# A new order of the weight units: the real stream first, real projections between quarters of the imaginary first matrix, whole top units last

## The edit

The units are put in the order W1r, W1i quarter 0, W2r, then (W1i quarter 1, k_r), (W1i quarter 2, q_r), (W1i quarter 3, v_r), then W2i, k_i, q_i, v_i, and the four top units, which are no longer split but multiplied whole, in float32, against x loaded a second time. The buffers `h` and `s_t` hold one stream instead of two, the measurement weights go through the raw slots, and the small works of each stage are placed anew: the real GELUs one unit apart, from the third unit of the imaginary first quarter on, and the imaginary ones inside and behind v_r.

```diff
-UNITS += [("W1i", b, g) for b in range(G) for g in range(G)]
+UNITS += [("W1i", 0, g) for g in range(G)]
 UNITS += [("W2r", n, g) for n in range(N) for g in range(G)]
-UNITS += [("k_r",), ("q_r",)]
+for _b, _name in enumerate(("k_r", "q_r", "v_r")):
+    UNITS += [("W1i", _b + 1, g) for g in range(G)] + [(_name,)]
 UNITS += [("W2i", n, g) for n in range(N) for g in range(G)]
-UNITS += [("k_i",), ("q_i",)] + [("top", 0, g) for g in range(G)] + [("v_r",), ("v_i",)]
+UNITS += [("k_i",), ("q_i",), ("v_i",)] + [("top", 0, g) for g in range(G)]
...
-HOME = {U_OF["o_r",]: 0, U_OF["o_i",]: 1, U_OF["meas_r",]: 2, U_OF["meas_i",]: 3}
+HOME = {U_OF["o_r",]: 0, U_OF["o_i",]: 1}
...
-TURN_BEFORE = {U_OF["W1i", 0, 0] + 4 + 3 * b: [("turn_h_r", b)] for b in range(G)}
-for _b in range(G):
-    TURN_BEFORE[U_OF["W2r", 0, 0] + 4 + 3 * _b] = [("turn_h_i", _b)]
+TURN_BEFORE = {U_OF["W1i", 0, 2] + b: [("turn_h_r", b)] for b in range(G)}
...
+TURN_AFTER = {("v_r", n): ("turn_h_i", n - 1) for n in range(1, N)}
...
 # TensorE
+    def top_unit(g):
+        out = begin(("top", 0)) if g == 0 else bank(m, ("top", 0))
+        wait_loaded(U_OF["top", 0, g])
+        pe.wait_ge(s.x_back, 16 * G)
+        last = whole(out, m.x_back[:, g * D:(g + 1) * D], raw_of(m, U_OF["top", 0, g]), g == 0, False)
+        if g == G - 1:
+            last = add_bias(out, ("top", 0))
+        last.then_inc(s.tensor_done, 1)
...
 # ScalarE
-    gelu_at = {w1_i + 4 + 3 * b: (0, b) for b in range(G)}
-    gelu_at.update({w2_r + 4 + 3 * b: (1, b) for b in range(G)})
+    gelu_at = {U_OF["W1i", 0, 2] + b: (0, b) for b in range(G)}
+    gelu_at.update({U_OF["W2i", 0, b - 2]: (1, b) for b in range(2, G)})
...
-                if name[0] == "k" and n == 0:
-                    encoded_hi(STREAMS.index(name[2]), N - 1)
+                if (name, n) == ("k_i", 0):
+                    encoded_hi(1, N - 1)
+                if name == "v_r" and 1 <= n < N - 1:
+                    gelu(1, n - 1)
+                    hidden_hi(1, n - 1)
...
 # VectorE
-    normalise_at = {w1_i + b: (0, b) for b in range(G)}
-    normalise_at.update({w2_r + b: (1, b) for b in range(G)})
-    hidden_at = {w1_i + 6 + 3 * b: (0, b) for b in range(G)}
-    hidden_at.update({w2_r + 6 + 3 * b: (1, b) for b in range(G)})
+    normalise_at = {U_OF["W1i", 0, b]: (0, b) for b in range(G)}
+    hidden_at = {U_OF["W1i", 0, 3] + b: (0, b) for b in range(G)}
+    hidden_at.update({U_OF["W2i", 0, b - 2]: (1, b) for b in range(2, G)})
...
+        if UNITS[u] == ("v_r",):
+            for b in range(G):
+                normalise(1, b)
...
 # GpSimd's queue: x once more, for the top units
+    pool.wait_ge(s.tensor_done, AT["W2i", N - 1, G - 1])
+    for g in range(G):
+        pool.dma_start(m.x_back[:, g * D:(g + 1) * D], io.x[g]).then_inc(s.x_back, 16)
```

More of the change, by code:

```diff
@@ L52 @@
 U_OF = {unit: u for u, unit in enumerate(UNITS)}
-STORED = {u: u for u in range(len(UNITS))}
+LAST_UNIT = len(UNITS) - 1
+_laid = [("W1" + ri, b, g) for ri in STREAMS for b in range(G) for g in range(G)]
 for _ri in STREAMS:
-    STORED[U_OF["k_" + _ri,]], STORED[U_OF["q_" + _ri,]] = U_OF["q_" + _ri,], U_OF["k_" + _ri,]
-LAST_UNIT = len(UNITS) - 1
+    _laid += [("W2" + _ri, n, g) for n in range(N) for g in range(G)] + [("q_" + _ri,), ("k_" + _ri,)]
+_laid += [("top", 0, g) for g in range(G)] + [("v_r",), ("v_i",), ("int_r", 0), ("int_i", 0), ("o_r",), ("o_i",)]
+_laid += [("int_" + ri, n) for n in range(1, N) for ri in STREAMS] + [("meas_r",), ("meas_i",), ("post",), ("top_z",)]
+STORED = {U_OF[unit]: k for k, unit in enumerate(_laid)}
 def width(u):
     return C * H2 if u == LAST_UNIT else UNIT
-WHOLE = U_OF["int_r", 0]
-HOME = {U_OF["o_r",]: 0, U_OF["o_i",]: 1, U_OF["meas_r",]: 2, U_OF["meas_i",]: 3}
+HOME = {U_OF["o_r",]: 0, U_OF["o_i",]: 1}
 RAW_SLOT, RAW_TURN, RAW_BEFORE, _turn = {}, {}, {}, []
@@ L76 @@
         _turn.append(_u)
-TURN_BEFORE = {U_OF["W1i", 0, 0] + 4 + 3 * b: [("turn_h_r", b)] for b in range(G)}
-for _b in range(G):
-    TURN_BEFORE[U_OF["W2r", 0, 0] + 4 + 3 * _b] = [("turn_h_i", _b)]
+TURN_BEFORE = {U_OF["W1i", 0, 2] + b: [("turn_h_r", b)] for b in range(G)}
+for _n in range(N):
+    TURN_BEFORE.setdefault(U_OF["W2r", _n, G - 1] + 2, []).append(("turn_s_r", _n))
+TURN_BEFORE[U_OF["W2i", 0, 1]] = [("turn_h_i", G - 1)]
 for _n in range(N - 1):
-    TURN_BEFORE.setdefault(U_OF["W2r", _n + 1, 1], []).append(("turn_s_r", _n))
     TURN_BEFORE.setdefault(U_OF["W2i", _n + 1, 1], []).append(("turn_s_i", _n))
+TURN_AFTER = {("v_r", n): ("turn_h_i", n - 1) for n in range(1, N)}
+TURN_AFTER["k_i", 0] = ("turn_s_i", N - 1)
 TASKS = []
@@ L93 @@
             TASKS.append((_unit[0], _n))
-            if _unit[0][0] == "k" and _n == 0:
-                TASKS.append(("turn_s_" + _unit[0][2], N - 1))
-TASKS.insert(len(TASKS) - 1, ("turn_out_r", 0))
+            if (_unit[0], _n) in TURN_AFTER:
+                TASKS.append(TURN_AFTER[_unit[0], _n])
+TASKS.append(("turn_out_r", 0))
 TASKS += [("o_r", 0), ("turn_out_r", 1), ("turn_at_r", 0), ("o_r", 1), ("turn_out_i", 0), ("rr", 0), ("o_i", 0),
@@ L126, in last_task_of @@
     return unit if unit in AT else (unit[0], N - 1)
-HOME_AFTER = {U_OF["o_r",]: ("v_r", N - 1), U_OF["o_i",]: ("v_r", N - 1), U_OF["meas_r",]: ("v_i", N - 1),
-              U_OF["meas_i",]: ("v_i", N - 1)}
+HOME_AFTER = {U_OF["o_r",]: ("v_i", N - 1), U_OF["o_i",]: ("v_i", N - 1)}
 SUM_SLOT = [(U_OF["v_i",] + 1 + k % 3) % HI_SLOTS for k in range(N)]
-SUM_AFTER = [("top", 0, G - 2), ("top", 0, G - 1), ("v_r", N - 1), ("ss", 0)]
+SUM_AFTER = [("W2i", N - 1, G - 1), ("k_i", N - 1), ("q_i", N - 1), ("ss", 0)]
 TURNED_SUM_SLOT = U_OF["v_i",] % HI_SLOTS
@@ L160 @@
         _place(_task, 4 + _task[1])
-    elif _kind in ("q_r", "k_r"):
-        _place(_task, (0, 1, 2)[(_task[1] + N * (_kind == "q_r")) % 3])
+    elif _kind in ("k_r", "q_r", "v_r"):
+        _place(_task, _task[1])
     elif _kind == "turn_columns":
@@ L167 @@
         _next += 1
-SMALL_ORDER = ("k_r", "q_r", "k_i", "q_i", "v_r", "v_i")
+SMALL_ORDER = ("k_r", "q_r", "v_r", "k_i", "q_i", "v_i")
 def small_index(name, n):
@@ L262, in value_of @@
 def value_of(m, ri):
-    return (m.z[:, :] if ri == 0 else m.late[:, 0, :]).rearrange("p (n d) -> p n d", n=N)
+    return (m.late[:, 0, :] if ri == 0 else m.z[:, :]).rearrange("p (n d) -> p n d", n=N)
 def small_result(m, name, n):
@@ L488, in wide_unit @@
             pe.wait_ge(s.h_lo, ri * G + g + 1)
-            stationary = m.h[:, ri, :, g * D:(g + 1) * D]
+            stationary = m.h[:, :, g * D:(g + 1) * D]
         else:
@@ L510, in projection @@
             pe.wait_ge(s.s_lo, C * (ri * N + n + 1))
-            group(out, m.s_t[:, ri, :, n * D:(n + 1) * D], u, True, False)
+            group(out, m.s_t[:, :, n * D:(n + 1) * D], u, True, False)
             add_bias(out, (name,)).then_inc(s.tensor_done, 1)
-            if (name, n) == ("v_i", N - 2):
-                turn_out(0, 0)
-            if name[0] == "k" and n == 0:
-                turns([("turn_s_" + name[2], N - 1)])
+            if (name, n) in TURN_AFTER:
+                turns([TURN_AFTER[name, n]])
     def turn_out(ri, n):
@@ L531, in tensor_program @@
         turns(TURN_BEFORE.get(u, []))
-        if len(UNITS[u]) == 3:
+        if UNITS[u][0] == "top":
+            top_unit(UNITS[u][2])
+        elif len(UNITS[u]) == 3:
             wide_unit(u)
@@ L535, in tensor_program @@
             projection(u)
+    turn_out(0, 0)
     def output(ri, n):
@@ L755, in hidden_hi @@
         act.wait_ge(s.gelu_done, C * (k + 1))
-        nc.scalar.copy(m.h[:, ri, 0, b * D:(b + 1) * D], m.full[:, 0, :]).then_inc(s.h_hi, 1)
+        nc.scalar.copy(m.h[:, 0, b * D:(b + 1) * D], m.full[:, 0, :]).then_inc(s.h_hi, 1)
     def encoded_rows(ri, n):
@@ L769, in encoded_hi @@
         for c in range(C):
-            nc.scalar.activation(m.s_t[:, ri, 0, n * D + c * P:n * D + (c + 1) * P], bank(m, task)[:, c * P:(c + 1) * P],
+            nc.scalar.activation(m.s_t[:, 0, n * D + c * P:n * D + (c + 1) * P], bank(m, task)[:, c * P:(c + 1) * P],
                                  ACT.Identity, bias=column(m, "b2_" + STREAMS[ri], n * C + c)).then_inc(s.s_hi, 1)
@@ L839, in scalar_program @@
     x_hi(3)
-    w1_i, w2_r, w2_i = U_OF["W1i", 0, 0], U_OF["W2r", 0, 0], U_OF["W2i", 0, 0]
-    gelu_at = {w1_i + 4 + 3 * b: (0, b) for b in range(G)}
-    gelu_at.update({w2_r + 4 + 3 * b: (1, b) for b in range(G)})
[L844 to L848, removed]
+    gelu_at = {U_OF["W1i", 0, 2] + b: (0, b) for b in range(G)}
+    gelu_at.update({U_OF["W2i", 0, b - 2]: (1, b) for b in range(2, G)})
+    rows_at = {U_OF["W2" + STREAMS[ri], n, G - 1]: (ri, n) for ri in range(2) for n in range(N)}
+    s_hi_at = {p + 3: (ri, n) for p, (ri, n) in rows_at.items() if (ri, n) != (1, N - 1)}
+    for u in range(U_OF["v_i",]):
         if u == 1:
@@ L851, in scalar_program @@
             nc.scalar.copy(m.columns[:, :], bank(m, ("turn_columns",))[:, 0:4]).then_inc(s.columns_taken, 1)
```

(74 more changed lines are left out.)

## What the kernel has to compute

```python
# per stream (r, i): encoder, 2048 -> 2048 -> 4 x 512
h = gelu(layernorm(x @ W1.T + b1) * g + be)         # exact GELU
s = (h @ W2.T + b2).reshape(B, 4, 512)
# projections, 512 x 512 each, applied to 4 groups of rows
qr, kr, vr = (heads(sr @ W.T + b) for W, b in real_weights)
qi, ki, vi = (heads(si @ W.T + b) for W, b in imaginary_weights)
ar = qr·kr + qi·ki ;  ai = qi·kr - qr·ki            # scores per head
w = softmax(sqrt(ar**2 + ai**2 + 1e-8) / 8)
attn_r, attn_i = (w·vr) @ Wo_r.T + bo_r, (w·vi) @ Wo_i.T + bo_i
# interference (int_Wr, int_Wi), superposition, measurement, post layer -> z (B, 512)
h = relu(concat([z, x]) @ W_top1 + b_top1)          # x part: 4 "top" units
y = relu(h @ W_top2 + b_top2) @ W_top3
```

## The kernel as it stood

| what | value |
|---|---|
| time before, median of 3 runs (lowest, highest) | 460.01 us (459.63, 464.33) |
| span of the profiled execution, slowest core; its own device time is not listed | 453.5 us |
| spans of the eight cores | 449.2 to 453.5 us |
| busy: TensorE, VectorE, ScalarE | 410.0, 339.5, 244.9 us |
| granted TensorE clock, core 0 | 0.981 |
| a wide unit on TensorE, in the plain stretch | 2.7 us |
| a projection on TensorE, 4 x (2.81 + 0.23) us | 12.2 us |
| a unit used whole on TensorE (o_r, 8 records) | 3.43 us |
| data moved | 103.01 MB; 337 to 346 GB/s in most of the first fifteen fortieths |
| `lo` splits of a unit, VectorE, x74 | 168.5 us |
| `hi` splits of a unit, ScalarE, x74 | 140.9 us |
| TensorE waiting for ScalarE's `hi`, for VectorE's `lo` | 13.7 us (11.9 of it at the start), 5.1 us |
| TensorE reaches the first output projection (o_r) at | 307.9 us |

### One profiled run, no edit

One profiled execution on the slowest core, in us unless ns is written; L12 is line 12 of the kernel. 1 busy time (PEld: TensorE's weight loads), 2 busy tenths in 40 slices (PEclk: granted clock), 3 DMA queues, 4 the chain that ended last, 5 costly groups with the idle time before them and its releaser, 6 DMA issues.

```text
span 453.5 us, 4497 instructions; the slowest of 8 cores (449.2 to 453.5 us)
## 1 busy us (share of the span) xinstructions
PE 410.0 (90%) x1722; PEld 306.3 (68%) x1722; DVE 339.5 (75%) x306; ACT 244.9 (54%) x290; POOL 16.0 (4%) x22
## 2 busy tenths in 40 slices
PE   0989997999989879999999999999899699968987
PEld 0667775887767768788777788875454255858856
DVE  1778777978897977499777999999797874793030
ACT  2566566788779889345777538232423355311232
POOL 2500000000000000000000000110000000000000
PEclk9999999899999989999999999999999899989998
DMA  7999999999999977239999328699978912000000
GB/s 215 321 345 343 340 340 342 327 338 343 343 346 326 311 257 278 94 104 312 335 344 341 139 92 249 186 311 305 310 217 277 232 47 69 2 0 1 0 0 1
DMA packets 15223, 103.01 MB, mean 227 GB/s; under 512 B 2057, under 2 KB 2190, under 8 KB 2914
## 3 DMA queue, kind: packets, MB, share of 16 engines
q1 hardware_dynamic: 13394, 93.85, 61.7%
q0 software_dynamic: 1520, 8.74, 7.6%
q10 hardware_dynamic: 288, 0.13, 0.1%
HBM read 102.72 MB, written 0.00 MB: 226 GB/s over the span
## 4 chain that ended last, share of the span: by engine, by line
PE 51%; DMA 21%; DVE 12%; ACT 11%; issue 4%; SPq 1%; ACTq 0%; DVEq 0%
PE banks L438 26%; DMA raw<-in_units 21%; PE banks L449 13%; DVE lo L1003 7%; ACT hi L727 4%; PE banks L651 3%; ACT full L748 2%; PE banks L465 2%; PE banks L457 2%; PE banks L677 2%; PE banks L636 2%; PE banks L601 2%; ACT late L924 1%; DVE h L1003 1%; ACT L748 1%
## 5 line engine op out<-in xcount | busy, mean ns | idle before, releaser
L1003 DVE TENSOR_TENSOR lo<-raw,hi 128x2048 fp32r<-128x2048 f32 x74 | 168.5, 2289 | 48.9 <-ACT hi L727 48.9
L727 ACT CAST hi<-raw 128x2048 fp32r<-128x2048 f32 x74 | 140.9, 1914 | 55.6 <-DMA raw<-in_units 52.5
L438 PE MATMUL banks<-hi,x 128*128 128x512 f32 x288 | 74.4, 401 | 13.1 <-ACT hi L727 13.1
L438 PEld LDWEIGHTS banks<-hi,x 128*128 128x128 f32 x288 | 54.0, 192 | 26.5 <-issue 15.2
L438 PE MATMUL banks<-hi,h 128*128 128x512 f32 x256 | 65.7, 400 | 0.6 <-ACT hi L727 0.6
L438 PEld LDWEIGHTS banks<-hi,h 128*128 128x128 f32 x256 | 48.3, 192 | 10.9 <-issue 1.0
L438 PE MATMUL banks<-hi,s_t 128*128 128x512 f32 x192 | 53.0, 397 | 0.0
L438 PE MATMUL banks<-lo,x 128*128 128x512 f32 x144 | 42.1, 415 | 3.9 <-DVE lo L1003 3.5
L438 PEld LDWEIGHTS banks<-hi,s_t 128*128 128x128 f32 x192 | 35.9, 188 | 8.4 <-issue 0.2
L438 PEld LDWEIGHTS banks<-lo,x 128*128 128x128 f32 x144 | 26.8, 195 | 15.0 <-DVE lo L1003 10.0
L438 PE MATMUL banks<-lo,h 128*128 128x512 f32 x128 | 34.6, 392 | 1.8 <-DVE lo L1003 1.6
(11 more groups left out here) (153 smaller groups left out, 419.9 us busy)
## 6 DMA issues: line engine op xcount, KB each, us to landing
raw<-in_units SPq DMA_DIRECT2D x84, 1024.0 KB, 11.0
sums<-in_units POOLq DMA_DIRECT2D x8, 1024.0 KB, 13.1
home<-in_units SPq DMA_DIRECT2D x4, 1024.0 KB, 11.9
z<-in_x SPq DMA_DIRECT2D x4, 256.0 KB, 10.7
raw<-in_top SPq DMA_DIRECT2D x1, 512.0 KB, 3.2
rows<-in_bias_rows POOLq DMA_DIRECT2D x1, 256.0 KB, 3.5
prod<-in_bias_rows POOLq DMA_DIRECT2D x2, 38.0 KB, 7.8
identity<-in_identity ACTq DMA_DIRECT2D x1, 64.0 KB, 6.7
```

The source lines that it names most:

```text
L438: product = nc.tensor.matmul(out, stationary[:, of, c * P:(c + 1) * P], w[part][:, c, :], start=start and here == (passes[0], 0), stop=sto ...
L727: nc.scalar.copy(split_of(m, u)[0], raw_of(m, u)).then_inc(s.hi_done, 1)
L1003: return nc.vector.tensor_tensor(out, whole, hi.bitcast(F32), ALU.subtract)
```

## Forecast, written ahead of the run

TensorE was taken as nearly full, idling 14.5 us between 12 and 250 us, mostly for weights. The terms 19 + 2.4 + 1 − 10 − 3 gave +9 to +10 us, so 470 us, range 456 to 481.

## Timing with the edit

Change in run time: +5.3%.

| | before | changed |
|---|---|---|
| time, first comparison: median of 4 runs (lowest) | 462.17 us (459.63) | 487.81 us (486.38) |
| ratio, first comparison | | 1.053, 95% interval 1.040 to 1.065 |
| the same two kernels once more, on another chip | 460.27 us | 488.06 us; ratio 1.060, 1.057 to 1.063 |
| span of the profiled execution | 453.5 us | 484.6 us (its own time 486.38 us) |
| TensorE reaches the first output projection | 307.9 us | 338.8 us |

A forecast was written before the change was run, and what follows sets the result against it.

The forecast's parts named there:

- The chain of 7.0 us per quarter: Real hidden layer: both splits, previous quarter's low part, GELU and copy run in sequence, 1.9 + 2.3 + 0.7 + 1.5 + 0.6 us.
- The wait of 5.6 us at the first transpose: Real hidden layer: TensorE arrives at 71.2 us, the normalised quarter at 76.8 us, so TensorE stands 5.6 us.
- The waits before W2r's quarters: At W2r: TensorE stands about 5.5 us before the first quarter and 4.3 us before each of three others.
- Eight units that took about 28 us then take 47 us: Real hidden layer's handover to W2r: eight units lengthen from about 28 to 47 us, 19 us lost.
- The top units used whole: Four top units, multiplied whole instead of split: cost TensorE 2.4 us more.
- A like wait at W2i, 1 us: Imaginary hidden layer at W2i: a wait like the real one's, adding 1 us.
- Ten microseconds of idle time go: Behind the imaginary first matrix's first two quarters: projections let the weight queue get ahead, removing about 10 us of TensorE idle time.
- Three microseconds in the tail: Tail: perhaps 3 us less idle time, as VectorE has 13.7 us less splitting beside the scores.

The follow-up runs named there:

- The last kernel: Changed kernel with second GELU buffer, spread real scores, and the real hidden layer's statistics, normalisation, GELUs, copies and low parts two units earlier: 467.1 us, ratio 1.014.

## Afterwards

### Why the prediction was right in direction and wrong in size

The direction and the main mechanism were right: slower, because the real hidden layer cannot be handed to W2r (the second real matrix) as fast as the new order asks. The size was not: 470 us with a range up to 481 us was forecast, and 487.8 us measured. Added was 9.4 us, and the two comparisons gave 26 and 28. The steps that failed are a loss of 7 us in and just before v_r, the projection ahead of W2i, for which the sum had no term, 10 us of idle time that was to go and of which some 3.5 us went, and 3 us in the tail that did not come.

**The main cause.** W2r needs the real hidden layer after four units of other work. Each quarter of it went through one chain over one GELU buffer, 7.0 us long where TensorE needs a quarter per 2.72 us, and TensorE reached the first transpose before its data, since VectorE took the last statistics 8.7 us after TensorE had ended the matrix. With a second GELU buffer the changed kernel fell from 1.060 to 1.040 times the time before; with the real scores spread over VectorE's order too it took 1.026, and with the normalisation and GELUs moved two units earlier as well, 1.014. The 1.060 and the 1.014 were measured on one chip, the two between on another. So of 6.0% of loss, 4.6 points were won back with the new order of the units left as it is. On one chip, and beside the spread scores, the second buffer took 12.4 us off (466.4 against 478.8 us). The old order with only its GELUs, transposes and low parts placed close together took 10.7 us more than before, 2.3%: both the early transpose (6.35 us of waiting) and the low parts 7.0 us apart are there without the rest of the change.

**The chain of 7.0 us per quarter, summed from single durations: right.** The low parts came 6.98 us apart.

**The wait of 5.6 us at the first transpose: right,** 5.50 us. **The waits before W2r's quarters: too long.** Some 5.5 us before the first and 4.3 us before each of the three others were forecast; 3.22, 3.53, 1.52 and 3.95 us were measured, 12.2 us against 18.4.

**"Eight units that took about 28 us then take 47 us": near, and in part by luck.** They took 50.6 us (67.9 to 118.6 us); before they took 28.3 us (65.4 to 93.7 us). That term was 19 us and measured 22 us. The waits were shorter than forecast and the matmuls longer: TensorE was busy 32.7 us in those 50.6, against 25.5 us of the 28.3 before, and only 1.2 us of that is two more transposes. The rest goes with TensorE's clock: between 75 and 120 us the granted clock was 0.77 against 0.96 before. Behind the waits of 5.50, 3.53 and 3.95 us groups of eight matmuls took 3.67, 3.78 and 3.78 us, not about 2.0, and from 113.2 to 118.6 us the granted clock was 0.53, which is near the lower level of 1.2 GHz instead of 2.4. The Trainium skill, "TensorE: Matmul & The Clock Gate", section "What's actually happening", says that the clock is gated down to 1.2 GHz when the array has been idle. The trace agrees for these three waits, while behind those of 3.22 and 1.52 us the eight matmuls took 2.06 and 2.12 us. The length of a wait alone does not tell which: in the kernel with the second buffer and the spread scores eight matmuls took 3.65 us behind a wait of 2.07 us. Slower matmuls between two quarters only fill time in which TensorE would have waited for the chain, so they cost time at the first transpose, where eight took 1.7 us longer, and at the last quarter, 5.3 us instead of some 2.9; this is read from the trace and was not tested. The prediction priced waits as idle time alone.

In the whole sum, TensorE was 8.7 us busier up to the first output projection. The top units used whole are 13.9 − 10.9 = 3.0 us of it (13.9 us whole, 4 x 2.72 us split); 2.4 us was forecast, where a unit used whole at 3.43 us gives 4 x (3.43 − 2.72) = 2.8. The other 5.7 us fit the slower matmuls.

```profile
323.56 13.89 PE L451 MATMUL banks<-raw,x_back 128*128 128x512 f32 x32
```

**"A like wait at W2i, 1 us", for the imaginary hidden layer: this step failed.** There was no term for the real stream's scores, which in the new order stand on VectorE ahead of the imaginary statistics. TensorE stood 5.05 us in v_r and 2.0 us shortly before, 7 us in all. With the scores spread over other places both went to 0.5 us or less each, but 4.0 us of waits for the imaginary hidden layer appeared at W2i; beside a second GELU buffer, the spread scores took 6.5 us off (466.4 against 472.9 us). It could have been worked out: four pairs at 4.6 us are 18.4 us, on an engine that also splits a unit in 2.29 us every 2.72 us wherever wide units follow each other.

**"Ten microseconds of idle time go": this step failed as well.** The idle time of 120 to 165 us fell from 6.7 to 3.2 us, and at W2i TensorE still waits once per quarter for the copied rows (1.0 to 1.4 us; 0.9 to 1.1 before). The forecast took the idle time for time in which weights arrive and counted on a queue that gets ahead. But in the kernel before TensorE itself waited 7.2 us for copied rows, 5.1 us for low parts and, behind the start, only 1.8 us for high parts. And the queue did not stay ahead: the slots filled while TensorE stood, but between 240 and 290 us ScalarE waited again for weights before 12 of its splits, 13.2 us in all, at a DMA share of 0.93 to 1.01. The copy of the rows stands behind such a split in ScalarE's order. So some 3.5 us came, not 10. Why the lead is used up so fast was not tested.

**"Three microseconds in the tail": wrong.** From the first output projection to the end it is 145.8 us against 145.6 us. The two waits there for VectorE, 3.9 us for `qk` and 4.0 for `prod` (3.9 and 3.7 before), did not change. That VectorE had fewer splits beside the scores gave nothing there, and why was not tested.

**What is open.** The last kernel is still 1.4% slower than before, some 6.5 us. Top units (3.0 us), 2.59 us for a late low part of a weight unit, four short waits before W2r's quarters (2.5 us together, as the low parts still come 3.9 us apart) and what stays of the lower clock add up to no less than that, but none was taken out alone.

### What to carry to other kernels

Work out a handover as the time of one whole turn of its chain over all engines, with every wait for a shared buffer in it, and compare that with the time in which the consumer takes one piece; busy shares (VectorE 69%, ScalarE 49% here) show nothing of it. When units are reordered, look at where each engine's other work falls in its own program order: statistics that wait behind a split for a unit two ahead, or behind 18 us of scores, are late however idle the engine is. And a wait that is taken away can come back at the next handover: of 7 us here, 4 came back. A wait of some microseconds on TensorE can cost more than its length: behind three of five such waits the matmuls ran at about half speed here. By the account above it costs that only where no other wait follows that would have taken up the time.

### What the runs showed of the hardware

- The granted clock is not only a matter of idle time. In the second trace of the changed kernel, on another chip, TensorE was busy 45.00 of 45.00 us between 120 and 165 us, with 188 matmuls at a granted clock of 0.88, where the first trace has 192 matmuls in 41.76 us busy at 1.00. Idle time within the stretch did not lower it there; on all eight cores it was 0.87 to 0.89. The kernel before had a mean of 0.92 to 0.96 on that chip, and the ratio between the two kernels was nearly the same (1.060 and 1.053).

```profile
120.00:165.00 45.00, 45.00 (x188) 37.45 (x187) 35.05 (x27) 32.37 (x33) 0.00 (x0) 0.88 0.99 327
```

- A change of ScalarE's function cost 1.28 us and nothing behind it. The Trainium skill, "ScalarE: Activation LUTs", section "What ACT_TABLE_LOAD costs", gives about 1283 ns for the load and some 1380 ns of drain on top; the load agrees, but here the function's first instruction began at once after the load (77.22 + 1.28 = 78.50, start 78.52), and the line before ended where the load began. The measurement decides: 1.3 us.

```profile
75.31 1.90 ACT L739 CAST hi<-raw 128x2048 fp32r<-128x2048 f32 x1 [0.96 <-DMA raw<-in_units]
...
77.22 1.28 ACT L748 ACT_TABLE_LOAD   x1
...
78.52 0.20 ACT L748 ACTIVATE norm<-norm 128x1 f32<-128x1 f32 x1
```
